# Token part: positions counted from the centre, phases and sines for one half, read in reverse for the other

**Profile.** The page is one execution under the profiler, slowest core; times in us unless marked ns, Lnnn a source line. Parts: engine busy times, 40 slices in busy tenths (PEclk is TensorE's granted clock), DMA queues, the critical chain, the costliest instruction groups (busy, mean ns, idle before and its releaser), DMA issues. The chain is left out here.

```text
span 3338.1 us, 56441 instructions
## 1 busy us (share of the span) xinstructions
PE 3014.3 (90%) x17449; PEld 2658.7 (80%) x17449; DVE 2815.2 (84%) x3266; ACT 2359.9 (71%) x4689; POOL 1960.4 (59%) x1204
## 2 busy tenths in 40 slices
PE   2556677999999999999999999999999989699998
PEld 2455556889898989898988989898988879677776
DVE  8937889998999999999999998999999963377776
ACT  5748998978788888979797878888887730133333
POOL 0035988677676767676767677676767640033333
PEclk9777888999999999999999999999999999899999
DMA  1264544666666666666666676666666565511111
GB/s 41 64 230 136 168 158 164 224 239 220 231 221 245 224 214 246 228 244 223 229 229 230 212 251 209 237 228 233 238 221 243 211 242 189 219 46 58 52 52 58
DMA packets 231615, 634.75 MB, mean 190 GB/s; under 512 B 18464, under 2 KB 109856, under 8 KB 230688
## 3 DMA queue, kind: packets, MB, share of 16 engines
q1 hardware_dynamic: 231328, 631.25, 53.9%
HBM read 574.30 MB, written 56.89 MB: 189 GB/s over the span
## 5 line engine op out<-in xcount | busy, mean ns | idle before, releaser
L922 POOL TENSOR_TENSOR la_y<-la_y,la_z 128x1024 f32<-128x1024 f32 x512 | 1229.2, 2404 | 664.0 <-DVE la_z L1348 656.3
L1338 DVE TENSOR_TENSOR_SCAN la_ps_d<-la_da,la_ps_d 128x1024 f32<-128x1024 f32 x512 | 1170.1, 2285 | 86.9 <-PE la_ps_d L1571 46.3
L1081 ACT ACTIVATE la_da<-la_dt,la_a 128x255 f32<-128x255 f32 x2048 | 870.5, 504 | 0.6
L1069 ACT ACTIVATE la_dts<-la_dtx_t,la_bc_tok 128x512 f32<-128x512 f32 x1024 | 683.3, 720 | 51.3 <-PE la_ps_d L1571 43.0
L1348 DVE TENSOR_TENSOR la_z<-la_ps_d,la_c_all 128x1024 f32<-128x1024 f32 x512 | 622.9, 1217 | 22.9 <-POOL la_y L922 5.2
L1571 PE MATMUL la_ps_d<-la_ident,la_dts 128*128 128x128 f32 x4096 | 550.8, 279 | 87.2 <-ACT la_dts L1069 39.2
L1571 PEld LDWEIGHTS la_ps_d<-la_ident,la_dts 128*128 128x128 f32 x4096 | 484.5, 144 | 154.7 <-issue 93.4
L1595 PE MATMUL la_ps_p<-la_u_t,la_ring 128*128 128x256 f32 x2032 | 495.4, 393 | 17.0 <-DVE la_t L1377 9.2
L1586 PE MATMUL la_ps_q<-la_e_hi,la_x_hi 128*128 128x384 f32 x2048 | 482.9, 357 | 21.9 <-DMA la_e_lo<-wlo_scratch 13.9
L1595 PEld LDWEIGHTS la_ps_p<-la_u_t,la_ring 128*128 128x128 f32 x2032 | 391.0, 198 | 66.8 <-issue 17.9
L1586 PE MATMUL la_ps_q<-la_e_lo,la_x_hi 128*128 128x384 f32 x2048 | 443.3, 337 | 0.0
(11 more groups left out here) (266 smaller groups left out, 3465.4 us busy)
## 6 DMA issues: line engine op xcount, KB each, us to landing
la_e_hi<-whi_scratch SPq DMA_DIRECT2D x246, 768.0 KB, 4.3
la_e_lo<-wlo_scratch SPq DMA_DIRECT2D x246, 768.0 KB, 6.0
la_ring<-in_w_in SPq DMA_DIRECT2D x127, 512.0 KB, 4.3
la_c_all<-c_scratch SPq DMA_DIRECT2D x128, 256.0 KB, 5.1
la_ring<-in_w_out SPq DMA_DIRECT2D x64, 512.0 KB, 5.7
whi_scratch<-la_e_hi SPq DMA_DIRECT2D x32, 384.0 KB, 2.3
wlo_scratch<-la_e_lo SPq DMA_DIRECT2D x32, 384.0 KB, 3.4
ff_h<-h_scratch SPq DMA_DIRECT2D x17, 512.0 KB, 3.7
```

What stands on the lines that cost most here:

```text
L922: G.tensor_tensor(y[:, ch], y[:, ch], z[:, s % 2], ALU.add).then_inc(y_added, 1)
L1069: A.activation(dts[:, t % 2, j], dtx_t[:, j, half * HP:(half + 1) * HP], ACT.Copy, scale=bc_tok[:, slot, j, n:n + 1]).then_inc(dts_ready, 1)
L1081: A.activation(da[:, t % DA_SLOTS, i, 1:T], dt[:, slot, c, 1:T], ACT.Exp, scale=a_w[:, c, n:n + 1])\
L1338: V.tensor_tensor_scan(ps_d[:, s % 2], da[:, s % DA_SLOTS].rearrange("p i t -> p (i t)"), ps_d[:, s % 2], 0.0, ALU.mult, ALU.add).then_inc ...
```

**Timings so far.**

- timed runs: 3334.26, 3336.85, 3343.86 us; median 3336.85 us
- the profiled execution's own time: 3339.85 us
- its span: 3338.1 us
- busy over the span: PE 90%, VectorE 84%, ScalarE 71%, GpSimd 59%
- VectorE's instructions of the token stage: from the start to 174.4 us
- 86 to 104 us: busy of 18 us: VectorE 17.79, ScalarE 17.91, TensorE 9.44
- 139 to 157 us: busy of 18 us: VectorE 17.79, ScalarE 10.66, TensorE 8.81

**Reference program.**

```python
dt = jnp.exp(log_dt)                                  # (256,)
Cc = C[..., 0] + 1j * C[..., 1]                       # (16, 256, 64)
w = -jnp.exp(log_w_real) + 1j * w_imag                # (256, 64)
dtA = w * dt[:, None]
K = dtA[:, :, None] * jnp.arange(512)
Cm = Cc * (jnp.exp(dtA) - 1.0) / w
h = 2 * jnp.einsum('chn,hnl->chl', Cm, jnp.exp(K)).real
```

**Patch.** Near positions 0..63 plus 0.5 are the distances from the centre of the near range, 63.5. The far positions get 63.5 added for their phases. Phases, sine and cosine are made for the 64 distances only, in tiles of half the size. The cosine serves both halves of the near range, for the lower half in reverse order; the sine is made with either sign (`nsin`, and a new tile `psin` for the lower half). The two products with the decay become four, each over half of the near positions, and the counts of `e_ready` and `trig_step` follow.

```diff
@@ -37,6 +37,8 @@
     QB = 512 // L0
     BANKS = QC // QB
     DECAYS = 4
+    LH = L0 // 2
+    CENTRE = (L0 - 1) / 2
 
     with ExitStack() as ctx:
         def sb(name, shape, dt=F32):
@@ -65,10 +67,13 @@
         far_decay = sb("tk_far_decay", [P, Q, L1])
         far_re = sb("tk_far_re", [P, Q, L1])
         far_nim = sb("tk_far_nim", [P, Q, L1])
-        phase = sb("tk_phase", [P, 2, QC, L0])
-        turns = sb("tk_turns", [P, QC, L0])
+        near_pos = sb("tk_near_pos", [P, LH])
+        far_pos = sb("tk_far_pos", [P, L1])
+        phase = sb("tk_phase", [P, 2, QC, LH])
+        turns = sb("tk_turns", [P, QC, LH])
         decay = sb("tk_decay", [P, DECAYS, QC, L0])
-        nsin = sb("tk_nsin", [P, 2, QC, L0])
+        nsin = sb("tk_nsin", [P, 2, QC, LH])
+        psin = sb("tk_psin", [P, 2, QC, LH])
         e_re = sb("tk_e_re", [P, 2, QC, L0])
         e_nim = sb("tk_e_nim", [P, 2, QC, L0])
         p_t = sb("tk_p_t", [P, 2, QC, CH, L1])
@@ -132,7 +137,7 @@
 
             def exps_of(k):
                 if k >= DECAYS:
-                    act.wait_ge(e_ready, 2 * (k - DECAYS + 1))
+                    act.wait_ge(e_ready, 4 * (k - DECAYS + 1))
                 for q in range(QC):
                     last = A.activation(decay[:, k % DECAYS, q], pos[:, 0:L0], ACT.Exp,
                                         scale=a[:, k * QC + q:k * QC + q + 1])
@@ -142,11 +147,12 @@
                 slot = k % 2
                 act.wait_ge(phase_ready, k + 1)
                 if k >= 2:
-                    act.wait_ge(e_ready, 2 * (k - 1))
+                    act.wait_ge(e_ready, 4 * (k - 1))
                 A.activation(nsin[:, slot], phase[:, slot], ACT.Sin, scale=-TURN).then_inc(trig_step, 1)
-                act.wait_ge(trig_step, 3 * k + 1)
+                A.activation(psin[:, slot], phase[:, slot], ACT.Sin, scale=TURN).then_inc(trig_step, 1)
+                act.wait_ge(trig_step, 4 * k + 2)
                 A.activation(phase[:, slot], phase[:, slot], ACT.Abs).then_inc(trig_step, 1)
-                act.wait_ge(trig_step, 3 * k + 2)
+                act.wait_ge(trig_step, 4 * k + 3)
                 A.activation(phase[:, slot], phase[:, slot], ACT.Sin, bias=half_pi[:], scale=-TURN)\
                     .then_inc(trig_step, 1)
 
@@ -215,9 +221,9 @@
 
                 qs, ph = slice(k * QC, (k + 1) * QC), phase[:, k % 2]
                 if k >= 2:
-                    dve.wait_ge(e_ready, 2 * (k - 1))
-                link(V.tensor_tensor(ph, turn[:, qs].unsqueeze(2).broadcast_to([P, QC, L0]),
-                                     pos[:, 0:L0].unsqueeze(1).broadcast_to([P, QC, L0]), ALU.mult))
+                    dve.wait_ge(e_ready, 4 * (k - 1))
+                link(V.tensor_tensor(ph, turn[:, qs].unsqueeze(2).broadcast_to([P, QC, LH]),
+                                     near_pos[:].unsqueeze(1).broadcast_to([P, QC, LH]), ALU.mult))
                 link(V.tensor_scalar(turns[:], ph, MAGIC, MAGIC, ALU.add, ALU.subtract))
                 V.tensor_tensor(ph, ph, turns[:], ALU.subtract).then_inc(phase_ready, 1)
 
@@ -243,10 +249,14 @@
                 count[0] += 4
                 dve.wait_ge(dve_step, count[0])
                 V.tensor_tensor(p_im[:, slot], p_t[:, 0], p_t[:, 1], ALU.subtract).then_inc(p_ready, 1)
-                dve.wait_ge(trig_step, 3 * k + 3)
+                dve.wait_ge(trig_step, 4 * k + 4)
                 dve.wait_ge(decay_ready, k + 1)
-                V.tensor_tensor(e_re[:, slot], phase[:, slot], decay[:, k % DECAYS], ALU.mult).then_inc(e_ready, 1)
-                V.tensor_tensor(e_nim[:, slot], nsin[:, slot], decay[:, k % DECAYS], ALU.mult).then_inc(e_ready, 1)
+                lower, upper = slice(0, LH), slice(LH, L0)
+                for e, above, below in ((e_re, phase, phase), (e_nim, nsin, psin)):
+                    V.tensor_tensor(e[:, slot, :, upper], above[:, slot], decay[:, k % DECAYS, :, upper], ALU.mult)\
+                        .then_inc(e_ready, 1)
+                    V.tensor_tensor(e[:, slot, :, lower], below[:, slot, :, ::-1], decay[:, k % DECAYS, :, lower], ALU.mult)\
+                        .then_inc(e_ready, 1)
 
             dve.wait_ge(loaded, 16 * 4)
 
@@ -266,11 +276,14 @@
             dve.wait_ge(positions, 4)
 
             by_far = [P, Q, L1]
-            far_pos = pos[:, L0:].unsqueeze(1).broadcast_to(by_far)
-            link(V.tensor_tensor(far[0][:], turn[:].unsqueeze(2).broadcast_to(by_far), far_pos, ALU.mult))
+            link(V.tensor_scalar(near_pos[:], pos[:, 0:LH], 0.5, None, ALU.add))
+            link(V.tensor_scalar(far_pos[:], pos[:, L0:], CENTRE, None, ALU.add))
+            link(V.tensor_tensor(far[0][:], turn[:].unsqueeze(2).broadcast_to(by_far),
+                                 far_pos[:].unsqueeze(1).broadcast_to(by_far), ALU.mult))
             link(V.tensor_scalar(far[1][:], far[0][:], MAGIC, MAGIC, ALU.add, ALU.subtract))
             V.tensor_tensor(far[2][:], far[0][:], far[1][:], ALU.subtract).then_inc(far_phase, 1)
-            V.tensor_tensor(far[3][:], a[:].unsqueeze(2).broadcast_to(by_far), far_pos, ALU.mult).then_inc(far_arg, 1)
+            V.tensor_tensor(far[3][:], a[:].unsqueeze(2).broadcast_to(by_far),
+                            pos[:, L0:].unsqueeze(1).broadcast_to(by_far), ALU.mult).then_inc(far_arg, 1)
             phases(0)
 
             exp_parts(a[:], t[0][:, 0], t[1][:, 0], t[2][:, 0], ti[:, 0])
@@ -329,7 +342,7 @@
             for k in range(CHUNKS):
                 slot = k % 2
                 pe.wait_ge(p_ready, 2 * (k + 1))
-                pe.wait_ge(e_ready, 2 * (k + 1))
+                pe.wait_ge(e_ready, 4 * (k + 1))
                 if k >= 2:
                     pe.wait_ge(staged, BANKS * (k - 1))
                 for q in range(QC):
```

**After the run.** The edit hardly moved the run time (-0.45%).

| | before | after |
|---|---|---|
| timed, median | 3337.32 us (3334.26 to 3343.86, 6 runs) | 3320.78 us (3319.75 to 3328.53, 6 runs) |
| ratio | | 0.9955, 95% interval 0.9941 to 0.9969 |
| span of the profiled execution | 3338.1 us | 3318.9 us |
| one chunk on VectorE, start to start | 17.51 us | 14.97 us |
| VectorE's last instruction of the token stage ends | 174.40 us | 159.50 us |

The account below looks back on a forecast made before the run. VectorE was taken to set the token stage's pace: 16.1 us saved on phases in the loop, less 1.2 for cutting the products, makes 14.9 us off 3336.85, giving 3322 us, range 3314 to 3331 us.

Parts of the forecast that it names:

- VectorE bounds the stage, ScalarE's savings do not count: Token stage's chunk loop: VectorE issues without a gap, 17.51 us a chunk; ScalarE waits for phases, 39.7 us over four chunks.
- The phases of a chunk fall from 5.80 to 3.12 us: VectorE's phases in the chunk loop: half-size product, rounding and subtraction save 2.68 us a chunk, 16.1 us in all.
- Only six of the eight calls that make phases, one per chunk, count: Six phase calls lie in the loop; two in the prologue precede a 1.62 us wait for ScalarE and give nothing.
- Cutting the two products with the decay into four costs 0.15 us a chunk: VectorE's products with the decay in each chunk: 4.68 us instead of 4.53, eight times, 1.2 us back.
- A reversed read costs what a forward one does: VectorE's products with the decay: reading backwards was taken to cost the same as forward, which no profile row showed.
- the strongest way to no gain: Reversed reads halve VectorE's rate: sixteen products at 1.07 us more each add 17 us, giving 3339 us; chance of slower 0.05.
- The shift passes on whole: The layer stage begins only after the token stage's last store, so the whole shift should pass to the kernel's end.

**Why the prediction held.**

The main cause: VectorE sets the pace of the chunk loop in the token stage, and the change takes 17.51 - 14.97 = 2.54 us off each of the six chunks that still make phases there. With the phases of those six chunks made at full width again, and everything else left changed, the kernel took 3339.77 us, 1.0002 of the kernel before (0.9991 to 1.0012): the gain is VectorE's phase time in the loop.

The forecast was 3322 us, from a sum of 14.9 us saved; measured were 3320.78 us against 3337.32 before, 16.5 us by the medians and 15.0 by the means. Point by point:

- *VectorE bounds the stage, ScalarE's savings do not count.* It held. ScalarE's four short operations for a chunk take 4.17 us from the first start to the next chunk's first (36.55 to 40.72 in the prologue), before 5.77 (36.58 to 42.35). With two extra sines per chunk given to it, 1.74 us and so more than the 1.60 that the change took off, VectorE's part of the stage ended at 159.60 instead of 159.50 us. The starts of two chunks' sines on ScalarE, before and after:

```profile
36.58 1.89 ACT L146 ACTIVATE tk_nsin<-tk_phase 128x2048 f32<-128x2048 f32 x1
42.35 1.89 ACT L146 ACTIVATE tk_nsin<-tk_phase 128x2048 f32<-128x2048 f32 x1
36.55 1.04 ACT L151 ACTIVATE tk_nsin<-tk_phase 128x1024 f32<-128x1024 f32 x1
40.72 1.04 ACT L151 ACTIVATE tk_nsin<-tk_phase 128x1024 f32<-128x1024 f32 x1
```

- *The phases of a chunk fall from 5.80 to 3.12 us.* They measured 3.12. The rounding, whose half size no row of the kernel before had, was estimated at 0.69 us from the fixed part of another instruction, and took 0.69.
- *Only six of the eight calls that make phases, one per chunk, count.* It held. The two in the prologue end in front of a wait for ScalarE's cosine, which grew from 1.62 to 6.52 us. With those two at full width again the wait was 1.16 us, and VectorE's last token instruction ended 0.22 us later. Had all eight counted, VectorE would have ended 5.4 us earlier still.
- *Cutting the two products with the decay into four costs 0.15 us a chunk.* They take 4.66 us against 4.53, so 0.13. Made alone in the kernel before, the cut gave 4.65 us, and the kernel took 3339.58 us, 1.0000 of the kernel before.
- *A reversed read costs what a forward one does.* This was assumed, and the strongest way to no gain, 3339 us, was a reversed read at half the rate. Both take 1218 ns, over 16 instructions each in the changed kernel.
- *The shift passes on whole.* It held on average. The sum said 14.9 us; VectorE ends 14.90 us earlier, and the first load of the layer stage is issued at 174.46 instead of 189.38 us, 14.92 earlier. Behind that the shift wanders, although the code is the same: the first of the layer stage's 512 scans starts 15.87 us earlier, the others between 13.6 and 18.3, the last one 15.92.

The first load, and the first and the last scan, each in the kernel before and then in the changed one:

```profile
189.38 1.35 SPq L726 DMA_DIRECT2D la_hin<-h_scratch  x2
174.46 1.35 SPq L739 DMA_DIRECT2D la_hin<-h_scratch  x2
263.47 2.29 DVE L1338 TENSOR_TENSOR_SCAN la_ps_d<-la_da,la_ps_d 128x1024 f32<-128x1024 f32 x1 [7.66 <-PE la_ps_d L1571]
247.60 2.30 DVE L1351 TENSOR_TENSOR_SCAN la_ps_d<-la_da,la_ps_d 128x1024 f32<-128x1024 f32 x1 [7.66 <-PE la_ps_d L1584]
2717.01 2.28 DVE L1338 TENSOR_TENSOR_SCAN la_ps_d<-la_da,la_ps_d 128x1024 f32<-128x1024 f32 x1
2701.09 2.29 DVE L1351 TENSOR_TENSOR_SCAN la_ps_d<-la_da,la_ps_d 128x1024 f32<-128x1024 f32 x1
```

So 14.9 us of the gain are traced to their instructions, and the rest stays open: it is within the scatter, and no run ties it to the change. The spans of the two profiled executions differ by 19.2 us, of which 3.3 arise behind the last scan; the profiled execution of the kernel before was itself 2.5 us above that kernel's median. Six runs of the changed kernel alone lie 8.8 us apart, and the interval (10 to 20 us) holds 14.9. The forecast of VectorE's end was earned by its terms; that the total came within 1.3 us of the forecast is in part luck.

The scatter also has to be kept in mind with the experiments. With the prologue's phases at full width, and with the extra sines, the medians were 3325.44 and 3325.42 us, 4.7 and 4.6 us above the changed kernel's, though VectorE's token part ended at the same time within 0.22 us. In their traces the first scan starts 1.70 and 2.19 us after the changed kernel's. With the extra sines, 1.79 us of this was there when the first load was issued, as TensorE's last sums of the token stage took 8.87 us at a granted clock of 0.81, not 7.20 at 1.00. What sets that clock from one run to the next stays open.

**What to carry to other kernels.**

Price a change by the start-to-start time of the engine that never waits in the loop, and count only the calls inside it: work taken off ahead of a wait for another engine returned nothing here, as the wait grew by the same amount. A symmetry that halves an elementwise input is worth taking on the bounding engine when the mirrored half can be read with a negative step; what it costs is one more instruction per split (0.13 us for two here). Check the slack of the other engines as well: here ScalarE took another 1.74 us per chunk and had 1.80 us of waiting left in its fullest two chunks. And read differences of a few microseconds in 3,300 from start times in the traces, as medians of five to seven runs moved by some 4.6 us though VectorE's part did not.

**What the runs showed of the hardware.**

- VectorE reads an fp32 operand backwards, in 16 rows of 64 elements a partition, at the rate of a forward read: 1218 ns for 128x1024 in both directions. The Trainium skill, page "Vector Engine (DVE) Microarchitecture Reference", section "Measured stream behaviour on trn2", says a port streams at full rate only in runs of at least two adjacent 4-byte words that begin on an 8-byte boundary. A downward run of 64 words kept the full rate in this trace.
- Half the width is not half the time: 1225 against 2291 ns for the product of the phases, 694 against 1227 ns for the rounding. The Trainium skill, page "VectorE: DVE Perf Modes", section "The TRN2 errata — SBUF-src ops pay a fixed extra latency per instruction", has (N + 151) / 0.96 ns for an add of two fp32 tensors (tensor_tensor), found exact at 512 and 2,048 elements. That gives an estimate of 1224 ns at 1,024 elements and 2291 at 2,048; the trace agrees within 1 ns for the product of the phases, and the products with the decay at 1,024 lie 6 ns below.
- Instructions with no wait between them start closer than they last: 69.42 to 70.55 is 1.13 us, with 1.22 us each. Four of them cost 4.66 us, not 4.88.
- The same 128 matmuls of TensorE, the sums of the last chunk, took 7.20 us in four of the six traces, at a granted clock of 1.00, and 8.87 us in the two others, at 0.81.
